# A decoder block on eight cores: the opening's 37 matmuls on the tile `idle` taken out

## The chip, the cores and the metric

The kernel is one program, written instruction by instruction with its own semaphores, that runs on all eight cores of one Trainium2 chip. The cores share nothing while it runs. The metric is the device time of the slowest core in microseconds (us), the median of several executions.

## What is computed

Two sequences of 512 tokens with 128 channels pass through one decoder block: causal attention with 16 heads of 8 channels and a position slope for each head, cross attention to 77 context tokens followed by a two-layer MLP, and a mixture of eight experts in which each expert takes its 128 best tokens. Each of the three stands behind a layer norm and is added to its input.

```python
x = x + attn(layernorm(x), W_qkv, W_o)
x = x + xattn_and_mlp(layernorm(x), ctx_768, Wq, bq, Wk, bk, Wv, bv, W1, b1, W2, b2)
x = x + experts(layernorm(x), gate_w, w1, w2)
# attention, shapes b=2, h=16, s=512, hd=8:
scores = einsum('bhqd,bhkd->bhqk', q, k) * hd ** -0.5 - slopes * (pos_k - pos_q)
weights = softmax(where(pos_k > pos_q, finfo.min, scores))
```

## The kernel before, in words

Four cores work on each sequence. Each of them computes the attention of the whole sequence, and in the end the expert layer for its own 128 tokens. The tokens stand in four tiles of 128, and these in two halves of two tiles.

**The order.** A text table, `ORDER_TABLE`, lists steps. Every engine walks through the whole table (`play`) and carries out those steps for which it has a handler, so it is one order for all engines. The numbers behind a step are a half or group, a part, and the PSUM banks it uses. The steps of the opening are: `ls` and `lx` (VectorE: statistics and normalised tokens `xn` of a half), `p1` (GpSimd: `rstd`), `xt` (TensorE turns `xn`), `xc` (ScalarE copies it out as `xnT`), `kz1`, `qproj` and `kproj` (projections of keys and queries), `qpart`, `kpart`, `qrest`, `krest` (a number is split into three bf16 parts, by ScalarE with TensorE subtracting each part), `kwrite`, `qwrite`, `kread`, `qread` (SyncE's transfers of these parts to DRAM and back into the tiles `Ks` and `Qs`), and `mx0`, `np0`, `nt0`, `sc0`, `ex0` (the row maxima and scores of the first two tiles, in four groups of heads, `mx0 0` to `mx0 3`).

**TensorE's start.** A handler `fill n k` (line 977) issues n matmuls of the tile `idle`, which holds zeros, against itself: 128x128 weights, 256 columns, bf16, into bank k, whose content nobody reads. Ahead of the table TensorE waits for VectorE's memset of `idle` (`s_idle`, line 989) and issues `WARM` = 30 of them (line 990). Then it waits for the identity matrix (`s_ident`), and the table begins. The step `fill 7 7` stands between `xt 0` and `xt 1` and issues seven more. `xt` (`turn_xn`, recorded at line 986) waits for `s_xn1`, which VectorE raises when a half of `xn` is written.

**What follows.** `kz1` and `kproj` are recorded at line 1000, `qproj` at lines 1021 and 1024, `qrest` at 1030, `krest` at 1014, and `mx0` at lines 1048, 1053 and 1056; VectorE's maxima over the banks that `mx0` fills are line 800, and the next `mx0` needs them, as it uses the same banks. From about 26 us on the scores of the last two tiles (lines 1137 to 1175) read `Ks` and `Qs`. The expert layer at the end is line 1338 (hidden layer), 1346 (output) and 1331 (ranks), after four transposes at line 1357. The tile `idle` is also read by ScalarE, for a first exponential.

Of the kernel before, what the change touches and what calls it, by code (L numbers as in the profile page):

```python
# [14 lines left out]
P = 128  # L15
# [6 lines left out]
W = TH * P  # L22
# [73 lines left out]

ORDER_TABLE = """
ls 0, fx, ls 1, p1 0, lx 0, p1 1, wqs, xt 0 0, fill 7 7, lx 1, xc 0 0, xt 1 1, kz1 2, xc 1 1, qproj 0 3, kz 0 2,
qproj 1 4, q0c 3, kz 1 2, kproj 0 6, qpart 0 4, kproj 1 7, kza 6, qwrite 0, qrest 0 4, mx0 0 0 1 2 3, kpart 0 0 6,  # L100
kpart 1 0 7, qpart 1 4, kwrite 1 0, krest 0 0 6, krest 1 0 7, mr0 0 0 1 2 3, qrest 1 4, qwrite 1, kpart 0 1 6,
vproj 0 5, hw, kpart 1 1 7, kwrite 0 0, krest 0 1 6, qpart 2 4, krest 1 1 7, kwrite 1 1, vc 0 5, ctx 4, kpart 0 2 6,
# [49 lines left out]

def decoder_block(nc, x, first, ctxw, late, rows, own, before, k_fixed, q_fixed, k2_fixed, pick, picks, mw1, mw2, out):
    HIDDEN = 3
    WARM = 30
    ctx = ExitStack()
    with ctx:
        def sb(name, shape, dt=F32):
            return ctx.enter_context(nc.sbuf_tensor(name, shape, dt))

        def sem(name):
            return ctx.enter_context(nc.semaphore(name))

        def cut(tile, *widths):
            at, res = 0, []
            for w in widths:
                res.append(tile[:, at:at + w])
                at += w
            return res

        bank = ctx.enter_context(nc.psum_tensor("bank", [P, 8, S], F32))
# [21 lines left out]
        idle = sb("idle", [P, S], BF16)  # L193
# [8 lines left out]
        wk2_sb, wv2_sb, ctxT_sb = cut(ctxw_sb, C, C, MP)  # L202
        late_sb = sb("late_sb", [P, 6 * C + 4 + E])
        woT_sb, wq2_sb, w1_sb, w2_sb, b1_sb, _, gw_sb = cut(late_sb, C, C, 2 * C, 2 * C, 2, 2, E)
        rows_sb = sb("rows_sb", [P, 2 * C])
        bv_sb, b2_sb = rows_sb[0:M, 0:C], rows_sb[:, C:2 * C]
# [5 lines left out]
        kz = sb("kz", [P, G, W])  # L212
# [73 lines left out]
        s_idle = sem("s_idle")  # L286
# [679 lines left out]
        def _(pe):  # L966
            held = {}

            def take(k, done, count):

                if k in held:
                    pe.wait_ge(*held.pop(k))
                if done is not None:
                    held[k] = (done, count)
                return ps[k]

            def fill(n, k):

                bank = take(k, None, 0)  # L980
                for _ in range(n):
                    pe.matmul(bank[:, 0:W], idle[:, 0:P], idle[:, 0:W], start=True, stop=True)  # L982

            def transposed(bank, tiles):
                for i, src in enumerate(tiles):
                    ins = pe.transpose(bank[0:src.shape[1], i * P:i * P + P], src, ident[:])  # L986
                return ins

            pe.wait_ge(s_idle, 1)
            fill(WARM, 7)  # L990
            pe.wait_ge(s_ident, 1)

            def turn_xn(b, k):
# [318 lines left out]
            def gate(m, k):  # L1312
# [3 lines left out]
                for lt, t in enumerate(tiles):  # L1316
# [5 lines left out]
                  "max": max_scores, "nmt": negmax, "sc": scores, "pv": values, "ot": output, "ont": turn_on,  # L1322
                  "res": residual, "x2t": turn_xn2, "q2": cross_queries, "cmx": cross_max, "cnt": cross_negmax,
                  "csc": cross_scores, "cv": cross_values, "cot": cross_output, "mt": turn_con, "mh": hidden_mlp,
                  "my": mlp, "x3t": turn_xn3, "ow": own_xn, "gg": gate, "fill": fill})

            def rank_spread(n):

# [135 lines left out]
```

## Time and profile before

| | us |
|---|---|
| three runs | 118.31, 118.39, 120.72 |
| their median | 118.39 |
| the profiled execution, its own time | 118.7 |
| its span on the slowest core (core 0) | 117.0 |
| spans of the eight cores | 114.2 to 117.0 |
| TensorE busy on core 0 | 104.1 (89% of the span) |
| VectorE, ScalarE, GpSimd busy | 74.0, 61.7, 38.0 |

### The profile page before, as it was taken

To read this page: it belongs to the slowest core of one execution; us is meant where nothing else is said; L and a number is where in the kernel's file an instruction comes from. 1 tells how busy PE (TensorE), PEld (TensorE's weight loads), DVE (VectorE), ACT (ScalarE), POOL (GpSimd) and SP (SyncE) were. 2 spreads that over 40 slices of the span, in tenths; PEclk is the share of its full clock that TensorE was granted. 3 is DMA by queue.
4 is the path that set the end of the run, shared out by engine and by line. 5 is a ranking of instruction groups with operands and counts; after the bars stand their busy time and mean duration, and the time that the engine had idled before them with its cause. 6 is when DMAs were issued, how large, how long until landed. Compare 5 with 4: busy or idle time off the path is not lost.

```text
span 117.0 us, 3635 instructions; the slowest of 8 cores (114.2 to 117.0 us)
## 1 busy us (share of the span) xinstructions
PE 104.1 (89%) x1400; PEld 79.9 (68%) x1400; DVE 74.0 (63%) x233; ACT 61.7 (53%) x138; POOL 38.0 (32%) x77
## 2 busy tenths in 40 slices
PE   5999978698999999999999979999978583999991
PEld 4777767467767766667665668668857373798991
DVE  5852644756969899988978214473477286263961
ACT  0517735455637868699747668936523227222420
POOL 6960171241582927532320853000023920000000
PEclk9999999999999999999999999999999997559999
DMA  1715532675249860766410000000000000000000
GB/s 58 159 41 117 155 86 78 81 201 158 92 130 245 292 180 35 195 172 179 137 48 6 0 6 0 6 0 6 3 3 0 0 0 0 6 0 0 0 0 22
DMA packets 5828, 8.46 MB, mean 72 GB/s; under 512 B 1183, under 2 KB 3727, under 8 KB 5807
## 3 DMA queue, kind: packets, MB, share of 16 engines
q0 software_dynamic: 1360, 4.48, 13.4%
q1 hardware_dynamic: 4002, 3.41, 11.1%
q10 hardware_dynamic: 450, 0.35, 1.5%
q8 instruction: 11, 0.18, 0.6%
q14 instruction: 5, 0.04, 0.1%
HBM read 7.58 MB, written 0.66 MB: 70 GB/s over the span
## 4 chain that ended last, share of the span: by engine, by line
PE 76%; DVE 9%; issue 6%; POOL 4%; ACT 3%; POOLq 0%; DVEq 0%
PE bank L1346 8%; PE bank L1175 7%; PE bank L986 7%; PE bank L1157 6%; PE bank L1338 5%; PE bank L1246 5%; PE bank L1134 4%; PE bank L1262 3%; PE bank L1048 3%; PE bank L1224 3%; PE bank L1098 3%; PE bank L1080 2%; PE bank L1137 2%; PE bank L1147 2%; PE bank L1056 2%
## 5 line engine op out<-in xcount | busy, mean ns | idle before, releaser
L815 DVE TENSOR_REDUCE nmax<-bank 128x1 f32<-128x384 f32 (+1 forms) x32 | 19.2, 618 | 2.6 <-PE bank L1139 2.5
L655 ACT ACTIVATE prob<-bank 128x512 f32<-128x512 f32 x28 | 16.4, 596 | 4.1 <-PE bank L1157 3.8
L800 DVE TENSOR_REDUCE nmax<-bank 128x4 f32<-128x1024 f32 (+1 forms) x8 | 7.3, 953 | 8.0 <-PE bank L1056 8.0
L550 POOL TENSOR_TENSOR rstd<-veps,neghalf 128x2 f32<-128x2 f32 (+1 forms) x8 | 5.5, 690 | 20.2 <-DVE veps L759 20.1
L693 ACT ACTIVATE prob<-bank 77x512 f32<-77x512 f32 x16 | 8.7, 593 | 3.4 <-PE bank L1250 3.4
L1157 PE MATMUL bank<-Qs,Ks 77*128 77x128 bf16 x112 | 10.5, 220 | 0.0
L545 POOL TENSOR_SCALAR_AFFINE_SELECT prob<-prob 128x512 f32<-128x512 f32 x8 | 5.1, 641 | 16.1 <-ACT prob L655 16.1
L1346 PE MATMUL bank<-mw_sb,hidden 128*128 128x128 f32 x64 | 9.9, 313 | 0.0
L1338 PE MATMUL bank<-xownT,mw_sb 128*128 128x128 f32 x64 | 9.3, 299 | 0.4 <-issue 0.4
L739 ACT ACTIVATE hidden<-bank 128x512 f32<-128x512 f32 x8 | 4.7, 595 | 9.3 <-PE bank L1338 9.3
L1338 PEld LDWEIGHTS bank<-xownT,mw_sb 128*128 128x128 f32 x64 | 8.5, 211 | 1.2 <-issue 1.2
L1175 PE MATMUL bank<-prob,Vs 128*32 128x128 f32 x224 | 9.3, 279 | 0.0
L1346 PEld LDWEIGHTS bank<-mw_sb,hidden 128*128 128x128 f32 x64 | 9.3, 227 | 0.0
L1157 PEld LDWEIGHTS bank<-Qs,Ks 77*128 77x128 bf16 x112 | 7.3, 98 | 2.8 <-issue 1.2
L951 DVE SCALAR_TENSOR_TENSOR ahead<-bank,p_own,before_sb 128x512 f32<-128x512 f32 x8 | 5.5, 747 | 5.8 <-PE bank L1331 5.8
L629 ACT ACTIVATE prob<-bank 128x768 f32<-128x768 f32 x8 | 6.2, 811 | 4.8 <-PE bank L1085 4.8
L537 POOL TENSOR_SCALAR_AFFINE_SELECT prob<-prob 128x512 f32<-128x512 f32 x8 | 5.1, 638 | 10.1 <-ACT prob L629 9.9
L982 PE MATMUL bank<-idle 128*128 128x256 bf16 x37 | 6.7, 360 | 1.3 <-DVE idle L766 1.3
L1139 PE MATMUL bank<-maskb,identb 128*128 128x128 bf16 x32 | 7.1, 220 | 0.0
L986 PE MATMUL bank<-ident,oT 128*128 128x128 f32 x32 | 6.5, 286 | 0.2 <-ACT oT L662 0.2
L1246 PE MATMUL bank<-q2T,k2m 32*77 32x128 f32 x128 | 6.6, 279 | 0.0
L1175 PEld LDWEIGHTS bank<-prob,Vs 128*32 128x32 f32 x224 | 5.3, 109 | 1.9 <-issue 0.5
(169 smaller groups left out, 229.5 us busy)
## 6 DMA issues: line engine op xcount, KB each, us to landing
mw_sb<-in_mw POOLq DMA_DIRECT2D x8, 512.0 KB, 5.1
Ks<-k_scr SPq DMA_DIRECT2D x8, 144.0 KB
Qs<-q_scr SPq DMA_DIRECT2D x4, 144.0 KB
late_sb<-in_late SPq DMA_DIRECT2D x1, 390.0 KB, 4.9
k_scr<-kparts SPq DMA_DIRECT2D x6, 64.0 KB, 2.1
x_sb<-in_x SPq DMA_DIRECT2D x2, 128.0 KB, 3.2
before_sb<-in_before POOLq DMA_DIRECT2D x1, 256.0 KB, 5.1
q_scr<-qparts SPq DMA_DIRECT2D x3, 64.0 KB, 3.1
```

The costliest lines, as they stand in the source:

```text
L655: act.activation(prob[n % PRB][:, i * S:(i + 1) * S], ps[k][:], ACT.Exp).then_inc(s_exp, 1)
L693: act.activation(prob2[t % 2][:, i * S:(i + 1) * S], ps[k][0:M], ACT.Exp, scale=SCALE).then_inc(s_cexp, 1)
L800: ins = dve.tensor_reduce(nmax0[n % 2][:, lt], four[:, :, cols], AX.X, ALU.max, negate=True)
L815: dve.tensor_reduce(nmax[n - NG][:, i:i + 1], ps[k][:, 0:key_blocks(n) * P], AX.X, ALU.max, negate=True)\
L982: pe.matmul(bank[:, 0:W], idle[:, 0:P], idle[:, 0:W], start=True, stop=True)
L986: ins = pe.transpose(bank[0:src.shape[1], i * P:i * P + P], src, ident[:])
L1139: pe.matmul(to[:, t * P:(t + 1) * P], identb[:], maskb[:], start=False, stop=True, skip_group_check=True)\
L1157: ins = pe.matmul(to[:, h * P:(h + 1) * P], Ks[0:USED, i // TH, G * g + h, i % TH * P:(i % TH + 1) * P], Qs[0:USED, G * g + h, lt * P:(lt ...
L1175: ins = pe.matmul(ps[k][VW * h:VW * h + VW, 0:P], Vs[:, j, G * g + h, :], prob[n % PRB][:, at:at + P], start=(j == 0), stop=(j == t), tile ...
L1246: pe.matmul(to_bank[0:M, j * P:(j + 1) * P], k2m[at, j, 0:M], q2T[at, t * P:(t + 1) * P], start=(j == 0), stop=False, tile_position=(VW * ...
L1338: ins = pe.matmul(bank[:, c * P:(c + 1) * P], mw1_sb[:, e, c * P:(c + 1) * P], xownT[:], start=True, stop=True)
L1346: ins = pe.matmul(y_slots[e], hidden[e % HIDDEN][:, c * P:(c + 1) * P], mw2_sb[:, e, c], start=(c == 0), stop=(c == NC - 1), skip_group_ch ...
```

## The change

All 37 matmuls on `idle` go: the 30 ahead of the table with the wait for `s_idle`, the seven of the step `fill 7 7`, and the handler. VectorE's memset of `idle` and ScalarE's use of it stay.

```diff
 ORDER_TABLE = """
-ls 0, fx, ls 1, p1 0, lx 0, p1 1, wqs, xt 0 0, fill 7 7, lx 1, xc 0 0, xt 1 1, kz1 2, xc 1 1, qproj 0 3, kz 0 2,
+ls 0, fx, ls 1, p1 0, lx 0, p1 1, wqs, xt 0 0, lx 1, xc 0 0, xt 1 1, kz1 2, xc 1 1, qproj 0 3, kz 0 2,
...
-    WARM = 30
...
-            def fill(n, k):
-
-
-                bank = take(k, None, 0)
-                for _ in range(n):
-                    pe.matmul(bank[:, 0:W], idle[:, 0:P], idle[:, 0:W], start=True, stop=True)
-
...
-            pe.wait_ge(s_idle, 1)
-            fill(WARM, 7)
             pe.wait_ge(s_ident, 1)
...
-                  "my": mlp, "x3t": turn_xn3, "ow": own_xn, "gg": gate, "fill": fill})
+                  "my": mlp, "x3t": turn_xn3, "ow": own_xn, "gg": gate})
```

TensorE's list from its first instruction on, before the change (an f32 matmul is one instruction here, `x2` is two of them in a row):

```order
L982 MATMUL bank<-idle 128x256 x30
L986 MATMUL bank<-ident,xn 128x128 x2
L982 MATMUL bank<-idle 128x256 x7
L986 MATMUL bank<-ident,xn 128x128 x2
L1000 MATMUL bank<-xnT,wk_heads 128x256
L1021 MATMUL bank<-xnT,wq_heads 128x256
L1024 MATMUL bank<-xnT,wq_heads 128x256
L1000 MATMUL bank<-xnT,wk_heads 128x256 x2
L1030 MATMUL bank<-qparts,negidentb 128x256
L1048 MATMUL bank<-kz,q0T 128x256 x4
```

The same place on TensorE after the change, with the line numbers of the new file:

```order
L978 MATMUL bank<-ident,xn 128x128 x4
L990 MATMUL bank<-xnT,wk_heads 128x256
L1011 MATMUL bank<-xnT,wq_heads 128x256
L1014 MATMUL bank<-xnT,wq_heads 128x256
L990 MATMUL bank<-xnT,wk_heads 128x256 x2
L1020 MATMUL bank<-qparts,negidentb 128x256
L1038 MATMUL bank<-kz,q0T 128x256 x4
```

The two turns of `xn` now follow each other with only the wait for `xn`'s second half between them, and TensorE's first instruction is the first of them. Nothing else moved on TensorE, and the lists of the other engines and queues are the same.

## Rows read from the trace of the kernel before

**Rows 1.** The page of core 0: its head, and the shares of the last chain.

```profile
span 117.0 us, 3635 instructions; the slowest of 8 cores (114.2 to 117.0 us)
...
PE 76%; DVE 9%; issue 6%; POOL 4%; ACT 3%; POOLq 0%; DVEq 0%
```

**Rows 2.** Chain of core 0's opening: start, us, what, count. Slowest core.

```profile
7.21 0.41 PE bank L986 x2
7.62 0.76 PE bank L982 x7
8.38 0.28 PE bank L986 x2
8.66 0.43 PE bank L1000 x2
...
9.96 0.86 PE bank L1000 x4
10.82 0.11 PE bank L1030
...
11.09 0.94 PE bank L1048 x16
...
12.20 0.56 PE bank L1056 x4
...
15.06 0.94 PE bank L1048 x16
```

**Rows 3.** Timeline of core 0: VectorE's second half of xn, TensorE's turn of it.

```profile
7.56 0.60 DVE L763 TENSOR_SCALAR xn<-x_sb,mv,rstd 128x128 f32<-128x128 f32 x2
...
8.22 0.44 PE L986 MATMUL bank<-ident,xn 128*128 128x128 f32 x2
```

**Rows 4.** Timeline of core 1's TensorE: the 30 matmuls and what follows.

```profile
1.25 6.23 PE L982 MATMUL bank<-idle 128*128 128x256 bf16 x30 [1.25 <-DVE idle L766]
7.32 0.38 PE L986 MATMUL bank<-ident,xn 128*128 128x128 f32 x2
```

**Rows 5.** Line 982 on core 0, two stretches: min/median/max ns, first to last start.

```profile
L982 PE MATMUL bank<-idle x23: 290/421/421, 1.3 to 5.9; 128*128 128x256 bf16 x23
...
L982 PE MATMUL bank<-idle x12: 272/273/273, 6.3 to 8.1; 128*128 128x256 bf16 x12
```

**Rows 6.** Stretches of core 0: busy us by engine, granted clock, DMA share, GB/s.

```profile
2.00:6.00 4.00, 4.00 (x21) 2.83 (x20) 3.54 (x14) 1.49 (x2) 3.83 (x12) 1.00 0.69 160
...
94.50:98.10 3.60, 1.55 (x14) 1.36 (x13) 3.10 (x21) 2.45 (x5) 0.00 (x0) 1.00 0.00 0
98.10:101.50 3.40, 3.06 (x17) 2.40 (x18) 0.55 (x4) 1.30 (x3) 0.00 (x0) 0.50 0.02 5
```

**Rows 7.** Chain of core 0's expert layer, at the low clock and the full.

```profile
98.44 0.61 PE bank L1357 x4
...
103.41 1.68 PE bank L1346 x8
...
105.98 0.89 PE bank L1346 x8
```

**Rows 8.** Span and mean granted clock of two cores.

```profile
core 3: 114.4 us, clock 1.000
...
core 5: 116.6 us, clock 0.984
```

**Rows 9.** Chains of cores 3 and 5: the start of the expert layer.

```profile
98.85 0.40 PE bank L1357 x4
...
101.08 0.40 PE bank L1357 x4
```

**Rows 10.** Waits of core 5's TensorE between 26 and 42 us: total, times, longest.

```profile
PE bank L1137 <- DMA Qs<-q_scr: 2.6, 2, 1.5
```

**Rows 11.** Timeline of core 0: the last key parts, the last three writes.

```profile
13.95 0.69 ACT L612 CAST kparts<-bank 128x256 bf16<-128x256 f32 x2
...
15.43 1.88 SPq L438 DMA_DIRECT2D k_scr<-kparts  x3
```

## The prediction, made before the changed kernel ran

> **What bounds the kernel now.** I read the page first: TensorE holds 76% of the chain that ended last, in a span of 117.0 us [rows 1]. A slower TensorE therefore reaches the end of the kernel unless it happens to be waiting. The question is what the 37 matmuls hold up, and what they do to the rate of the work behind them.
>
> The second view is the chain of the opening on core 0 [rows 2]. Up to 7.1 us it runs over GpSimd and VectorE to the normalised tokens `xn`; TensorE's 30 matmuls are not on it. The first turn (`xt 0`) starts at 7.21. The seven fills stand in the chain from 7.62, but VectorE writes the second half of `xn` until 7.56 + 0.60 = 8.16, and the turn that needs it starts at 8.22 [rows 3]. Then comes a piece in which TensorE waits for almost nothing: turns, three projections of 0.43 us, a double one of 0.86 and the first subtraction, until 10.93; then `mx0 0` from 11.09, with 12.20 + 0.56 - 11.09 = 1.67 us of work. The reader should see two kinds of ground here: 7.2 to 10.9 is dense, and behind it `mx0` returns every 4 us (11.09, 15.06) because VectorE's maxima stand between.
>
> The third view is the same instruction at two times [rows 5]. On core 0 23 idle matmuls start from 1.3 to 5.9 us, one every 4.6 / 22 = 0.209 us, with a median of 421 ns; those after 6.3 take 272 or 273 ns, and seven of them take 0.76 us [rows 2], 0.109 each. 256 columns in 0.209 us are 1.2 GHz, in 0.109 us 2.4 GHz. So TensorE begins at the low level and came to the full one at about 6 us, after 4.7 us without a pause. The column of the granted clock says 1.00 for this stretch [rows 6]; I go by the durations and take it that the column knows no value before the first rise. On core 1 the thirty lasted 6.23 us [rows 4]. With s of them slow, 0.209 s + 0.109 (30 - s) = 6.23 - 0.27 gives s = 27, so its rise came at about 1.25 + 5.6 = 6.9 us.
>
> **The change, part by part.**
>
> The time of the fills themselves. The 30 run beside VectorE's and GpSimd's work. On core 0 they are over before 7.21; on core 1 the first turn comes at 7.32, 0.11 us later [rows 4]. The seven hold back the second turn by at most 8.22 - 8.16 = 0.06 us [rows 2, 3]. The gain lies between 0 and 0.2; I take 0.1.
>
> What the clock takes back. Without them TensorE's first instruction is the turn at 7.21, alone for a moment, and dense work begins at 8.22. The rise, moved by the start of the work, would come at 7.21 + 4.7 = 12 us at the earliest, and at 8.22 + 5.6 = 13.8 at the latest. What stands before it runs at half rate. The pieces of the chain from the second turn to the subtraction are 0.28 + 3 x 0.43 + 0.86 + 0.11 = 2.54 us [rows 2]. The factor is 0.209 / 0.109 = 1.9 for the idle matmuls; for a group of eight f32 matmuls of the expert layer it is 1.68 / 0.89 = 1.9 as well [rows 7]. The loss is 2.54 x 0.9 = 2.3 us, less the gap of 0.16 before 11.09, in which something other than TensorE is late: 2.1. `mx0 0` then starts at 13.2 instead of 11.09.
> - Lower bound: the rise comes at 12.0. Until then 3.8 us at half rate do 2.0 us of the work, and the loss is 1.8.
> - Upper bound, with one rise: `mx0 0` is slow too where the rise comes at 13.8. 0.6 us of it at half rate lose 0.3, so 2.4. With all of `mx0 0` slow it is 2.3 + 1.67 x 0.9 = 3.8.
> I take 2.2, as the slowest cores before are a mix of both kinds.
>
> The Trainium skill, "TensorE: Matmul & The Clock Gate", section "What's actually happening", has the low level as the default and activity as what releases it, so it speaks against this change; by it the sum would have the sign given here. The trace agrees: 421 ns, then 272 ns for one and the same instruction [rows 5]. The same section holds the ramp for less than 1% of a typical span; that is the fourth case below.
>
> Who passes the delay on. `mx0`, VectorE's maxima and the exponentials form a ring with a period of 4 us that has no slack, so the delay moves all of it. There is slack in the path over DRAM. ScalarE has the last key parts at 13.95 + 0.69 = 14.64, but SyncE issues the last write only until 15.43 + 1.88 = 17.31, and the reads come behind it [rows 11]. SyncE is behind by 2 us through its own issue time, 0.63 us for each of the three, so part of a delay is lost there. Cores that later wait for `Qs`, up to 2.6 us on core 5 [rows 10], get some of it back: between 0 and 0.8, I take 0.3. A core without that wait gets nothing.
>
> The late fall of the clock. In the gate's softmax TensorE has little to do (1.55 busy us of 3.6), and from 98.10 core 0 runs at 0.50 [rows 6]. It started the expert layer at 98.44 and needed 117.0 - 98.44 = 18.6 us to its end; core 3, at full clock, 114.4 - 98.85 = 15.6 [rows 1, 7 to 9]. So the fall cost core 0 3.0 us. Core 5 fell as well (0.984) but needed 116.6 - 101.1 = 15.5, so it lost nothing there [rows 8, 9]. Core 5 is slow because of its DMA waits. The slowest core before is thus 117.0 with a costly fall or 116.6 without one. A shift of 2 us moves the quiet place against whatever decides the fall; I can't tell which core will pay, and leave the slowest core's share as it is: 0, with bounds of -0.4 (core 0 pays nothing, core 5 is the last) and +2.6 (core 5 pays 3.0 on top of its 116.6).
>
> The sum: 2.2 - 0.1 - 0.3 = 1.8, on top of core 0's or core 5's span. The profiled execution has a time of 118.7 for its span of 117.0, 0.3 above the median of 118.39. From the median: 118.39 + 1.8 = 120.2. Since the cores without a DMA wait give nothing back and core 0 is one of them, I round up to 120.4.
>
> **The rivals.**
> 1. Forecast: one half-rate stretch up to 12 to 14 us, +1.1 to +3.0: 119.5 to 121.4, most likely 120.4.
> 2. The clock stays low for long. `mx0` is made of short pieces with waits between them; if it isn't dense enough to bring the rise, and the dense piece was just missed on one core, that core pays 1.67 x 0.9 = 1.5 us for each of four rounds until 26 us, on top of 2.1. Part of it hides behind VectorE. +4 to +8: 122.4 to 126.4. For it: all cores must be lucky, since the slowest counts. Against: 4.9 us of dense work at half rate, from 8.22 to 13.1, is as long as the stretch before the rise on core 0.
> 3. The late fall hits a core that is already late: 116.6 + 3.0 + 1.8 = 121.4 against 117.0, +4.4: 122.8. For it: three of eight cores fell before, each at another moment.
> 4. It costs little: less than 1% of 117, about 0 to +1.1: 118.4 to 119.5. The mechanism would be an earlier rise than at 12, or SyncE's lag and the waits for `Qs` taking up most, or core 0's costly fall being gone. In this case also falls a change that does nothing, with the clock full from the start as the column says. The 421 ns speak against that. The Trainium skill's figure, named above, belongs here.
> 5. It gets faster. The shift carries the quiet place so that no core pays for a fall (-0.4 to 116.6), and core 5's 2.6 us of waits for `Qs` vanish. Then the slowest core's base lies between core 3's 114.4 and core 5's 116.6 [rows 8], say 115.2. The time passes below 116.0 if the span passes below 114.6 (117.0 - 2.4), so the early loss would have to be under nothing on that core, and under 0.2 even if the base were 114.4. The half-rate durations exclude that for dense work [rows 5].
>
> **How the numbers follow.** Case 1 has 0.50, case 2 0.18, case 3 0.12, case 4 0.17, case 5 0.03. A measurement of this kernel can tell about 2% from no change: 2.4 us, or 120.76. A third of case 1 (0.17) and all of 2 and 3 lie above it: slower 0.47. Case 5 is faster: 0.03. The rest is 0.50. The range from 119.0 to 124.0 holds case 1, case 3, half of case 4 and nearly half of case 2, together 0.78.
>
> **What would show each step.** The first turn stays at 7.2 us, the second at 8.2. Line 1000's two instructions, now line 990, stand 0.43 us apart instead of 0.215. `mx0 0` starts between 12.7 and 13.4. The matmuls behind it are back at 272 ns for 256 bf16 columns by 14 us. The start of the expert layer is 1.5 to 2.4 us later on every core, and the fall of the clock there is on other cores. The prediction is wrong if `mx0 0` starts before 12.5; or if bf16 matmuls of 256 columns still take 421 ns at 16 us (case 2); or if the expert layer takes more than 16 us on a core that was late already (case 3).

## The result, and the profile after

The changed kernel takes 119.69 us (median of 20 runs, 118.61 to 123.2), the kernel before, timed again beside it, 118.58 (20 runs). The ratio is 1.008 with a 95% interval from 1.0043 to 1.0118: slower by about 0.9 us, and that is clear of the noise, though less than 2%. (The two medians are 1.1 us apart.) Most kernels here have slower executions among their own, with cores at a lower clock for longer: the ratios compare the fast ones alone, and the profiles shown of the kernel with 49 idle matmuls and of the two with SyncE held back are of slow ones (120.69, 122.81 and 123.63 us).

The page of the changed kernel, on its slowest core, and three rows of its view by core:

```profile
span 117.3 us, 3561 instructions; the slowest of 8 cores (115.7 to 117.3 us)
...
PE 75%; DVE 9%; issue 6%; POOL 5%; ACT 3%; POOLq 0%; DVEq 0%
```

```profile
core 3: 116.3 us, clock 0.984
core 4: 117.3 us, clock 0.985
core 5: 116.5 us, clock 0.985
```

Against [rows 1, 8] the slowest span hardly moved (117.0 to 117.3), but core 3 lost 1.9 us. The mean of the eight spans is the better measure of what the change did: 115.3 before, 116.5 after.

The chain of core 0's opening, the counterpart of [rows 2] (start, us, what, count):

```profile
8.21 0.69 PE bank L978 x2
8.90 0.85 PE bank L990 x2
9.75 0.85 PE bank L1011 x2
10.61 0.85 PE bank L1014 x2
11.46 1.71 PE bank L990 x4
13.17 0.21 PE bank L1020
13.38 1.02 PE bank L1038 x16
```

The second turn starts where it did (8.21 for 8.22). Each projection takes 0.85 us where it took 0.43, the double one 1.71 for 0.86, and `mx0 0` starts at 13.31 (its first matmul in the timeline) for 11.09. The column of the granted clock says 1.00 for the same stretch, as it did before [rows 6]:

```profile
8.20:11.00 2.80, 2.79 (x8) 2.31 (x9) 0.88 (x2) 0.80 (x3) 0.00 (x0) 1.00 0.49 107
```

Only the durations tell that it was the low level. They also show where a core came to the full one. Line 990's matmuls (min/median/max ns), on core 0 and on core 5:

```profile
L990 PE MATMUL bank<-xnT,wk_heads x6: 631/631/631, 8.7 to 12.5; 128*128 128x256 f32 x6
...
L990 PE MATMUL bank<-xnT,wk_heads x6: 379/379/634, 8.7 to 11.6; 128*128 128x256 f32 x6
```

On core 0 all six are slow; on core 5 the first two are, and the last four, which start from about 11 us on, are fast.

### The profile page after: what moved, and what is told of

Its sections match the earlier page's. It is cut to its first block, busy times and chain, and to the rows that moved or that the text cites. A ratio compares the mean times of both kernels' runs of the same rounds, so it can differ in the third digit from the quotient of the medians.

```text
span 117.3 us, 3561 instructions; the slowest of 8 cores (115.7 to 117.3 us)
## 1 busy us (share of the span) xinstructions
PE 98.2 (84%) x1363; PEld 75.1 (64%) x1363; DVE 74.1 (63%) x233; ACT 61.7 (53%) x138; POOL 38.0 (32%) x77
## 4 chain that ended last, share of the span: by engine, by line
PE 75%; DVE 9%; issue 6%; POOL 5%; ACT 3%; POOLq 0%; DVEq 0%
PE bank L1336 7%; PE bank L1165 7%; PE bank L978 7%; PE bank L1147 6%; PE bank L1236 5%; PE bank L1328 4%; PE bank L1124 4%; PE bank L1252 3%; PE bank L1038 3%; PE bank L1214 3%; PE bank L1088 3%; PE bank L1070 2%; PE bank L1127 2%; PE bank L1137 2%; PE bank L1046 2%
## 5 line engine op out<-in xcount | busy, mean ns | idle before, releaser
L978 PE MATMUL bank<-ident,xn 128*128 128x128 f32 x12 | 3.5, 350 | 8.1 <-DVE xn L762 8.1
L1336 PE MATMUL bank<-mw_sb,hidden 128*128 128x128 f32 x64 | 9.1, 295 | 0.0
L1328 PE MATMUL bank<-xownT,mw_sb 128*128 128x128 f32 x64 | 8.7, 284 | 0.4 <-issue 0.4
L1328 PEld LDWEIGHTS bank<-xownT,mw_sb 128*128 128x128 f32 x64 | 7.9, 197 | 1.2 <-issue 1.2
L1336 PEld LDWEIGHTS bank<-mw_sb,hidden 128*128 128x128 f32 x64 | 8.5, 210 | 0.0
L978 PEld LDWEIGHTS bank<-ident,xn 128*128 128x128 f32 x12 | 1.7, 168 | 9.4 <-issue 7.8
```

Of the source, the lines that this page charges most:

```text
L1328: ins = pe.matmul(bank[:, c * P:(c + 1) * P], mw1_sb[:, e, c * P:(c + 1) * P], xownT[:], start=True, stop=True)
L1336: ins = pe.matmul(y_slots[e], hidden[e % HIDDEN][:, c * P:(c + 1) * P], mw2_sb[:, e, c], start=(c == 0), stop=(c == NC - 1), skip_group_ch ...
```

## One sum for nine of the kernels

For each of nine kernels I took three numbers from the trace of every core and their mean over the eight: the start of `mx0 0`; the time that TensorE waited for DMAs between 20 and 45 us (all of it for `Qs` or `Ks`); and the start of the four transposes ahead of the experts' output (line 1357 before). With them stands the start of SyncE's first read of `Qs`.

| kernel | mx0 0 | first read | waits for DMA | line 1357 | line 1357 less the two | ratio to before |
|---|---|---|---|---|---|---|
| before | 11.16 | 17.77 | 0.96 | 99.43 | 87.3 | |
| changed | 12.96 | 18.70 | 0.14 | 100.46 | 87.4 | 1.008 |
| 30 only | 11.10 | 17.85 | 1.00 | 99.31 | 87.2 | 0.995 |
| seven only | 13.10 | 18.89 | 0.35 | 100.67 | 87.2 | 1.011 |
| 49 and seven | 12.46 | 19.15 | 0.94 | 100.73 | 87.3 | 1.008 |
| 15 and seven | 12.48 | 19.15 | 0.97 | 100.84 | 87.4 | 1.012 |
| changed, SyncE later | 12.94 | 20.21 | 1.61 | 102.09 | 87.5 | 1.019 |
| before, reads on GpSimd | 11.14 | 17.77 | 0.98 | 99.15 | 87.0 | 1.002 |
| changed, reads on GpSimd | 13.07 | 18.75 | 0.56 | 100.93 | 87.3 | 1.017 |

The last stage starts 87.0 to 87.5 us behind `mx0 0`, plus the waits. (Two kernels further down don't fit: 88.7 where 16 idle matmuls hold up line 1357's transposes themselves, and 88.4 where the clock of two cores fell in the middle.) So two things decide: when `mx0 0` starts, and how much of that TensorE gets back by waiting less for the transfers. The change moved `mx0 0` by 1.80 us and took away 0.82 us of waits; what is left is 1.0. The experiments below test both halves of this.

## Experiments on the opening

**The 30 alone.** Without the seven between the turns:

```diff
-... wqs, xt 0 0, fill 7 7, lx 1, ...
+... wqs, xt 0 0, lx 1, ...
```

> The 30 idle matmuls stay, the seven between the turns go. Theory (the loss of the change is the dense piece from 8.2 us on running at half rate): the full clock comes at 6 to 7 us as in the kernel before, line 1000 stays at 0.43 us for its two instructions, mx0 0 starts at 11.0 to 11.2, and the time is that of the kernel before within 0.3 us. Rival (the seven carry part of the effect, by keeping TensorE active between the turns): the clock falls or comes later, mx0 0 at 12 or later, and the time is 0.5 to 1.2 us above before.

Measured: ratio 0.995 (0.989 to 1.0008), which can't be told from the kernel before; `mx0 0` at 11.10 on the mean. Behind the 30, the seven do nothing for the clock and cost at most 0.06 us; the whole effect of the change lies in the 30.

**The seven alone.** The 30 ahead of the table out, the seven kept (the wait for `s_idle` moves into their handler):

```diff
-            pe.wait_ge(s_idle, 1)
-            fill(WARM, 7)
```

> The seven idle matmuls between the turns stay, the 30 ahead go. Theory: TensorE is at the low level when they run, so they take 7 x 0.21 = 1.5 us from 7.4 to 8.9 and hold the second turn back by 0.7 us (8.9 instead of 8.2); the dense work then goes at half rate until the clock rises, mx0 0 starts at 12.5 to 13.8, and the time is 1.0 to 1.8 us above before, not better than the changed kernel. Rival (a few idle matmuls just ahead of the work are enough to bring the clock): mx0 0 at 11.5 to 12.0, time within 0.5 us of before.

Measured: ratio 1.011 (1.0067 to 1.0154). TensorE's timeline on core 0 (start, us, line, tiles, shapes):

```profile
7.66 1.70 PE L982 MATMUL bank<-idle 128*128 128x256 bf16 x7
9.15 0.63 PE L986 MATMUL bank<-ident,xn 128*128 128x128 f32 x2
...
13.49 0.94 PE L1046 MATMUL bank<-kz,q0T 32*128 32x256 f32 x16
```

At the low level seven of them take 1.5 us and hold the second turn back to 9.15; 8.9 was expected. Yet `mx0 0` is hardly later than in the changed kernel (13.10 against 12.96 on the mean), since more of the projections then run at the full rate: line 998's four instructions from 12.14 on take 1.12 us there, the same four take 1.91 on core 0 of the changed kernel. Here the seven bought back about what they cost, no more.

**A late start at full clock.** 49 idle matmuls ahead, so that the work comes late but at the full rate:

```diff
-    WARM = 30
+    WARM = 49
```

> 49 instead of 30 idle matmuls ahead, seven between the turns as before. TensorE has the full clock but comes to its first turn about 19 x 0.109 = 2.1 us later (9.2 to 9.5 instead of 7.2), so this is a start as late as the changed kernel's dense piece ends, without any half-rate work. Theory (the delay is passed on, less what the transfers over DRAM give back): mx0 0 at 13.1 to 13.3, expert layer 1.2 to 2.2 us later than before on the mean of the cores, time 1.0 to 1.8 us above before. Rival (the delay would be swallowed, and the changed kernel's loss has another cause, such as the late fall of the clock): time within 0.4 us of before.

Measured: ratio 1.008 (1.0028 to 1.0131). On core 2:

```profile
1.25 8.30 PE L982 MATMUL bank<-idle 128*128 128x256 bf16 x49 [1.25 <-DVE idle L766]
9.39 0.38 PE L986 MATMUL bank<-ident,xn 128*128 128x128 f32 x2
...
13.15 0.94 PE L1048 MATMUL bank<-kz,q0T 32*128 32x256 f32 x16
```

The delay was smaller than I expected, 1.30 us on the mean, because on cores whose clock rose early the 49 were done by about 8. But all of the 1.30 arrives at line 1357 (99.43 to 100.73), and the mean of the eight spans rises by as much, from 115.3 to 116.6. The opening has no slack: a delay of TensorE reaches the end. And here the waits stay at 0.94, where they fell to 0.14 in the changed kernel. That is the difference between being late and being slow, taken up below.

**Half of the 30.** `WARM = 15`, with the seven.

> 15 instead of 30 idle matmuls ahead (1.25 to 4.5 us), the seven between the turns as before. TensorE is then idle from 4.5 to 7.2. Theory (what counts is that the clock has risen, and is still up, when dense work begins at 8.2): on cores where the rise came before 4.5 the work runs at full rate, on the others the seven run at half rate and the second turn comes at 9.1, as with the seven alone; mean of mx0 0 between 12.0 and 13.0, time 0.5 to 1.6 us above before. Rival (half of the idle matmuls do what all do): mx0 0 at 11.1 on all cores, time within 0.3 us of before.

Measured: ratio 1.012 (1.004 to 1.0206), no better than none at all. The same matmuls of lines 986 and 1000 on core 0 and on core 1:

```profile
1.25 3.38 PE L982 MATMUL bank<-idle 128*128 128x256 bf16 x15 [1.25 <-DVE idle L766]
7.21 0.41 PE L986 MATMUL bank<-ident,xn 128*128 128x128 f32 x2 [2.58 <-DVE xn L763]
...
8.50 0.60 PE L1000 MATMUL bank<-xnT,wk_heads 128*128 128x256 f32 x2
```

```profile
7.21 0.41 PE L986 MATMUL bank<-ident,xn 128*128 128x128 f32 x2 [2.57 <-DVE xn L763]
7.45 0.93 PE L982 MATMUL bank<-idle 128*128 128x256 bf16 x7
8.31 0.52 PE L986 MATMUL bank<-ident,xn 128*128 128x128 f32 x2
8.63 1.06 PE L1000 MATMUL bank<-xnT,wk_heads 128*128 128x256 f32 x2
```

Both cores turn `xn` at the full rate at 7.21 (0.41 us), after 2.6 us in which TensorE did nothing, so the clock had risen, though the 15 themselves had all run at half rate (15 x 0.209 is 3.1 of their 3.38 us). On core 0 it stays up. On core 1 it falls before 8.6, though TensorE had been busy again since 7.2, and the dense piece runs at half rate; here the column shows it:

```profile
8.50:11.90 3.40, 3.40 (x10) 2.77 (x10) 0.88 (x2) 1.12 (x3) 0.00 (x0) 0.51 0.58 117
```

Core 5 went the way of core 1, and core 6 slowed down during the seven (they take 1.41 us there for 0.93). On cores 2, 3, 4 and 7 there was no rise from the 15 at all: they still turn `xn` at half rate at 7.21 (0.66 us). One core of eight kept what the 15 had brought, and with eight cores the slowest counts.

## Experiments on what was given back

In the changed kernel `mx0 0` moved by 1.80 us, the last key parts of ScalarE by 1.88 (14.70 to 16.58 on the mean), but the first read of `Qs` by only 0.93. SyncE's timeline of core 0, the counterpart of [rows 11]:

```profile
17.13 1.89 SPq L437 DMA_DIRECT2D k_scr<-kparts  x3
19.06 0.75 SPq L458 DMA_DIRECT2D Qs<-q_scr  x1
```

The last write is issued 2.4 us after the last parts before and 1.5 after (means): SyncE had a backlog of issues, and TensorE's slower pace let it catch up. With 49 idle matmuls everything shifts as one, the first read by 1.38 against 1.30 for `mx0 0`, and nothing is given back. If that is right, holding back the reads by what SyncE had gained must bring the waits back:

```diff
+                if g == 0:
+                    for spare in spare_sb:
+                        sp.dma_start(spare[:], own).then_inc(s_spare, 16)
```

> The changed kernel with two spare transfers of 2 KB that SyncE issues ahead of the first read of Qs, about 0.45 us each. Theory (TensorE lost 1.8 us at mx0 0, but the first read of Qs came only 0.9 later, as SyncE had a backlog; the difference took away the waits for Qs and so gave back 0.8 us of the loss): the first read comes at 19.6 instead of 18.7, the waits for Qs rise from 0.14 to 0.7 to 1.1 us on the mean of the cores, the transposes of line 1347 come 0.6 to 0.9 us later (101.1 to 101.4), the time 0.5 to 1.0 us above the changed kernel. Rival (the give-back has nothing to do with when the reads start): transposes at 100.5, time as the changed kernel.

Measured: ratio 1.019 (1.015 to 1.023). The first read comes at 20.21, 1.5 us later and not 0.9: the two spare issues take 1.07 us, and on some cores the last writes ahead of them took longer to issue too. The waits rise by 1.47 us and line 1347 comes 1.63 us later. SyncE and then TensorE's waits on core 2, the worst:

```profile
20.18 1.07 SPq L458 DMA_DIRECT2D spare_sb<-in_own  x2
21.29 0.76 SPq L463 DMA_DIRECT2D Qs<-q_scr  x1
```

```profile
PE bank L1132 <- DMA Qs<-q_scr: 1.6, 2, 1.0
PE bank L1132 <- DMA Ks<-k_scr: 1.6, 1, 1.6
```

The ratios agree: 1.019 against the changed kernel's 1.008, with intervals that don't meet. So the give-back does hang on when the reads start.

The same edit on the kernel before:

> The same two spare transfers in the kernel before. Theory: there the waits for Qs are on the path already (0.96 us on the mean), so a first read 0.9 us later adds nearly all of it: waits 1.6 to 1.9 us, transposes of line 1357 at 100.1 to 100.3 instead of 99.4, time 0.6 to 1.0 us above before. Rival (the reads are bound by the DMA engines, so an earlier or later start of the issues doesn't matter, as moving four of them to GpSimd changed nothing): waits about 1.0, time within 0.3 us of before.

Measured: ratio 1.010 (1.0056 to 1.014), first read at 18.83, waits 2.21 on the mean of eight, both effects somewhat larger than expected. On six cores line 1357 starts at 100.8 on the mean, 1.3 us later than before. The other two, cores 3 and 6, start it at 105.4 and 103.9, 4 to 6 us later than before. Core 3's stretches, and the same of core 7:

```profile
30.00:34.00 4.00, 2.43 (x46) 1.90 (x46) 2.15 (x7) 1.61 (x3) 2.82 (x5) 0.99 0.34 112
34.00:44.00 10.00, 9.38 (x89) 6.58 (x82) 5.68 (x18) 3.49 (x7) 2.02 (x4) 0.50 0.59 183
```

```profile
30.00:34.00 4.00, 2.48 (x43) 2.08 (x42) 2.19 (x7) 2.32 (x4) 2.64 (x5) 1.00 0.35 109
```

On core 3 the clock fell at 34, and ten us ran at half rate; core 6 had the same from 29 to 39. It is tempting to put both falls down to the longer waits for transfers, but the trace doesn't bear that out. Core 6 had indeed waited 1.7 us for `Ks`, until 28. Core 3's waits ahead of its fall, however, were for ScalarE, and its only wait for a DMA, 0.6 us, ended at 35.9, when the clock had fallen:

```profile
PE bank L1142 <- ACT prob L634: 1.8, 2, 1.6
PE bank L1142 <- DMA Qs<-q_scr: 0.6, 1, 0.6
```

Cores 0 and 7 waited for DMAs for 3.4 and 3.7 us in all, and were as idle as core 3 (core 7 busy for 2.48 of the same 4 us, core 3 for 2.43), and kept the full clock. What brought the two falls stays open.

**Reads issued by GpSimd.** If the start of the reads matters, then fewer issues on SyncE should help. The four reads of `Ks` for the second half went to GpSimd's queue, ahead of its first causal step:

```diff
-ca0 0 0, qread 0, ...
+kread 1 0, kread 1 1, kread 1 2, kread 1 3, ca0 0 0, qread 0, ...
-            play({"pk": rank_picks, ..., "kread": read_k, ...
+            play({"pk": rank_picks, ..., "kread": read_half, ...
-            play({"pi": load_picks, ...
+            play({"kread": read_other_half, "pi": load_picks, ...
```

> The same edit on the kernel before. Theory: the waits for Qs and Ks (0.96 us on the mean of the cores, up to 2.9 on the slowest) go, the transposes of line 1357 start 0.7 to 1.0 us earlier on the mean, 98.5 to 98.7, and the time falls by 0.6 to 1.5 us below before; the change on top of this edit would then cost about 1.8 us instead of 1.1. Rival (the reads are bound by the DMA engines or by the landing of the writes, not by SyncE's issues; or GpSimd's issues hold up its own work): waits stay, time within 0.3 us of before.

> The changed kernel, with the four reads of Ks for the second half issued by GpSimd instead of SyncE, so that SyncE issues eight reads instead of twelve and the last Qs read leaves 3 us earlier. Theory (in the changed kernel the waits for Qs have all but gone, 0.14 us on the mean of the cores, because TensorE lost 1.8 us and the reads only 0.9): the reads are no longer what is late, so the expert layer starts at most 0.2 us earlier and the time is within 0.4 us of the changed kernel. Rival (the transfers still set the pace after the change): 0.7 us or more below the changed kernel.

Measured: 1.002 (0.9979 to 1.006) on the kernel before, 1.017 (1.0115 to 1.0226) on the changed one. My theory failed for the first: SyncE's last read goes out 2 us earlier (25.15 against 27.21 on the mean), and the waits stay at 0.98. For the changed kernel I had expected its own time within 0.4 us, and that failed too: the ratio rose from 1.008 to 1.017, though its profile shows only part of it (line 1357 0.5 us later, the mean of the spans 116.5 as before the edit). The waits even rise there, to 0.56; on core 0:

```profile
PE bank L1140 <- DMA Qs<-q_scr: 1.7, 2, 0.9
```

So issuing the series faster didn't shorten the waits. Whether the DMA engines are then full, or GpSimd's queue serves these reads late, these runs don't tell apart.

## Experiments on the late fall of the clock

In the changed kernel cores 4, 5 and 6 need 17.0 us from line 1347 to their end, the other five 15.5. The chain of core 4, the slowest (compare [rows 7]):

```profile
100.30 0.59 PE bank L1347 x4
100.89 1.81 PE bank L1336 x8
...
103.25 1.36 PE bank L1328 x8
104.60 0.89 PE bank L1336 x8
```

Eight matmuls of line 1336 take 1.81 us at first and 0.89 from 104.6 on. A fall that ends there cost 1.5 us; the other five cores fell at about 95 us, in the gate's latency chain, and lost nothing. To keep the clock up I put idle matmuls behind the first three hidden layers, where TensorE waits for the gate's softmax. First 16, in the changed kernel:

```diff
+            pe.wait_ge(s_idle, 1)
             pe.wait_ge(s_ident, 1)
...
+            quiet = take(prT_bank, None, 0)
+            for _ in range(16):
+                pe.matmul(quiet[:, 0:W], idle[:, 0:P], idle[:, 0:W], start=True, stop=True)
             pe.wait_ge(s_prparts, len(G_BLOCKS))
```

> The changed kernel, with 16 idle matmuls (1.75 us at the full clock) put where TensorE waits for the gate's softmax, behind the first three hidden layers of the experts. Theory (the late fall costs the slowest core 1.4 to 3.0 us in the changed kernel too): hardly a core shows a fall of the clock before its end, the expert layer takes 15.3 us on every core, and the time falls below the changed kernel by 0.5 to 1.5 us. Rival (the late fall costs nothing on the cores that are last): time equal to the changed kernel within 0.3 us, or above it if the 16 hold up the transposes of line 1347.

Measured: 1.0097 (1.0049 to 1.0145), not better. All eight cores need 15.5 us from the transposes on, but the transposes come at 101.8 instead of 100.5. On core 0:

```profile
101.05 2.12 PE L1347 MATMUL bank<-idle 128*128 128x256 bf16 x16
103.00 0.39 PE L1351 MATMUL bank<-identb,prparts 128*128 128x128 bf16 x4
```

The clock had fallen ahead of the hidden layers and stayed low. They took 5.5 us here, where they take 4.5 on core 0 of the changed kernel and 2.9 on a core at the full clock, and the 16 came on top. Then eight, in both kernels:

> The changed kernel with 8 idle matmuls behind the first three hidden layers, as tried on the kernel before. Theory (8 fit into TensorE's wait and keep the clock up behind it): no fall of the clock at 98 to 102 us, where three of the changed kernel's cores had one that cost 1.5 us each; expert layer 15.5 us on every core; the time falls by 0.3 to 1.0 us against the changed kernel, to 118.8 to 119.4. Rival (the last core is last for its transfers, not for its fall): time as the changed kernel, 119.5 to 120.

> The kernel before, with 8 idle matmuls (0.87 us at the full clock, 1.7 at half) behind the first three hidden layers, inside the 2.4 us in which TensorE waits for the gate's softmax. With 16 in the changed kernel the transposes came 1.4 us late, because the clock had mostly fallen before them and they ran at half rate. Theory: 8 fit into the wait at either rate, so nothing is held up; the falls at 98 to 101 us, which cost 1.5 to 3.0 us, no longer come, those at 93 to 96, which cost nothing, stay; the expert layer takes 15.5 us on all cores; the time falls by 0 to 1.0 us, as only some executions have a costly fall on their last core. Rival (8 are too few, or hold up the transposes): costly falls stay or the transposes come later, time at or above before.

```profile
97.91 1.04 PE L1347 MATMUL bank<-idle 128*128 128x256 bf16 x8
100.46 0.40 PE L1351 MATMUL bank<-identb,prparts 128*128 128x128 bf16 x4 [1.52 <-DVE prparts L935]
```

On this core of the changed kernel the eight end 1.52 us before the transposes could start, so they hold up nothing. On its cores 3 to 6, whose clock had fallen before the hidden layers, the transposes follow the eight without a wait, so a little may be lost there; the sum of the table is 87.4 with the eight as without them. All sixteen cores of the two profiles need 15.5 us for the rest. The ratio is 1.003 (0.9994 to 1.0072) for the changed kernel with them and 0.999 (0.9954 to 1.0023) for the kernel before with them. The costly fall is gone where the profile looks, but a gain in time can't be told from none: 1.003 and the changed kernel's 1.008 have overlapping intervals.

Last, the two harmless edits together, the 30 alone and the eight:

> The kernel before without the seven idle matmuls between the turns, and with 8 behind the first three hidden layers: the two edits that alone measured 0.995 and 0.999 of before. Theory: both hold nothing up, the gain is that of the late fall plus 0.05 us, together 0.2 to 0.8 us below before. Rival: both measured differences are noise, time within 0.2 us of before.

Measured: 1.0001 (0.9963 to 1.0039). The 0.995 of the first experiment, whose interval reached 1.0008, did not repeat, and no version here beats the kernel before.

## Why the prediction was right, and where it was off

I predicted 120.4 us, with a range from 119.0 to 124.0 and half of the chance on "within 2%". It is 119.69, or 1.1 us above the kernel before (0.9 by the ratio) where I had 2.0. That lies at the lower edge of case 1, which began at +1.1, although the bounds of its own terms, 1.8 less 0.2 less 0.8, reach down to 0.8. The sign and the mechanism hold; two terms of the sum were mis-sized, the loss too large and what comes back too small. Two of the signs I had named did not come as named. `mx0 0` was to start between 12.7 and 13.4, and a start before 12.5 was to be a sign of being wrong: the mean is 12.96, but cores 5 and 6 start it at 12.28 and 12.35. And the expert layer was to start 1.5 to 2.4 us later on every core: it runs from 2.4 later on core 0 to 1.6 us earlier on core 5, whose 2.9 us of waits for DMAs went.

- **What bounds the kernel.** That a delay in the opening reaches the end holds: 1.30 us of delay at `mx0 0` with 49 idle matmuls are 1.30 us at line 1357.
- **The time of the fills.** Gain taken: 0.1. Removing the seven moved `mx0 0` by 0.06 us on the mean. Holds for the seven; the share of the 30 wasn't measured by itself.
- **The loss at half rate.** I took 2.2 us. The mean is 1.80, from 0.98 on core 5 (11.30 to 12.28) to 2.28 on core 3 (11.08 to 13.36). The price, a factor of two for the dense piece, is right: 0.85 for 0.43. What failed is the time of the rise, "12 us at the earliest". On cores 5 and 6 it came between 10.4 and 11, in the third projection and less than 4 us after the first turn, and on core 4 shortly before 12; I had carried one rise of the trace, 4.7 us after the first matmul, over as a bound. Core 0 still runs at half rate at 12.5, 1.5 us and more after cores 5 and 6. The Trainium skill, "TensorE: Matmul & The Clock Gate", section "What's actually happening", says that the onset varies from run to run. These traces agree: core 5 starts `mx0 0` at 12.28 in this profile, and at 13.31 in that of the changed kernel with eight idle matmuls at its end, whose opening is the same.
- **What comes back.** I took 0.3 us out of 0 to 0.8, and it is 0.82 on the mean. The step named the right mechanism, SyncE's backlog ahead of the reads, and was right that a core without a wait gets nothing (core 0). What failed is the size: five cores had waits for DMAs before, 7.6 us together, and of these a single one of 1.1 us was left. The run with SyncE held back shows the mechanism: the waits return.
- **The late fall.** I left the slowest core's share as it was. In the profiled executions it was not the same: before, core 0 paid 3.0 us; after, core 4 pays 1.5 and is the last. Its transposes come 1.9 us later than core 0's did (98.44 to 100.30), close to the sum, but the rest takes 1.6 less (18.6 to 17.0), so the slowest span rose by only 0.3. Two executions don't settle its share in the median, nor do the runs: with the fall suppressed the changed kernel measured 1.003 and not 1.008, and the intervals overlap.
- **The rivals.** Case 2, a clock that stays low for long, did not come on any of eight cores: by 14.6 us all of them run `mx0 0` at its full rate (line 1046's four take 0.61 us, as they did before). Case 3, a costly late fall on a core that is late already, did not come either: the falls that cost 1.5 us hit cores 4, 5 and 6, whose transposes came earlier than the mean, and core 1, the latest (101.62), lost nothing. Case 4 had a part in the result: a rise that was earlier than 12 us on some cores and the returned waits, both of which that case had named, held the move to 0.9%. TensorE itself lost more, 1.80 us or 1.5%. The Trainium skill, "TensorE: Matmul & The Clock Gate", section "What's actually happening", puts the ramp below 1% of a typical span. The kernel's time agrees with that here, TensorE's own loss lies above it, and only the returned waits bring it below.
- In sum: 1.80 less 0.82 is 1.0 us, the expert layer adds 0.2 on the mean of the profiled cores (15.88 to 16.08), together 1.2, which is the move of the mean span, 115.3 to 116.5. The medians moved by 1.1.

## What to carry to other kernels

Idle matmuls ahead of the work are worth what the first dense piece would lose at half rate, and no more: here 2.5 us of projections lost 1.8, and because a transfer path beside TensorE caught up meanwhile, the kernel lost only 1.0. Here they had to reach up to the real work; half of them did no better than none, and seven placed just before the work cost what they gained. Before pricing a delay, ask which other path is late by then, and by how much it moves with the delay: "late" shifts everything, "slow" lets the others catch up.

## What I had not expected of the hardware

- The granted clock in the trace has no value before its first change and reads 1.00 there, while the durations show half rate (631 against 379 ns for one f32 matmul of 256 columns).
- The clock can rise after the matmuls that earned it have ended, and can fall while TensorE is busy again: core 0 and core 1 of the run with 15 idle matmuls.
- A fall of the clock can last 10 us although TensorE is busy for nearly all of them (9.38 of 10 us on core 3 of the kernel before with SyncE held back). It hit two of eight cores in that execution; a third, just as idle ahead of it, kept the full clock.
- Late falls in the gate's chain can be free or cost 1.5 to 3.0 us. In the profiles of before and changed, those at about 95 us slowed only the first hidden layers, behind which TensorE waits for the gate anyway, and cost nothing; those from 98 to 100 us reached into the dense work behind the transposes.
